# A decoder stack in FP32 on one core: two state slices added by transfer in six batches, or all four summed by TensorE

## What was changed

All eight batches take the form of batches 0 and 1: `SUMMED` is 4 everywhere, so that TensorE waits for the product (L584) itself and makes eight transposes in each unit, and the 96 transfers of the scan are not issued. GpSimd's order loses its 96 `S` entries; the other letters keep their sequence, and the orders of the other engines are as they were.

```diff
-SUMMED = (4, 4, 2, 2, 2, 2, 2, 2)
+SUMMED = (4, 4, 4, 4, 4, 4, 4, 4)
...
     "pool": (
-        "FFFGWWWSGFSWSWSSSSSSWWVSSSWSSSSSGSFWSWSSSSSSWWSVSSWSSSSSFSGSWSWSSSSWSWSVSSWSSSSSGSWSFWSSSSSWWSVSSSWSSSSSGFSWSW"
-        "SSSSSWWSVSSSWSSSSSGSSWWSSSSSSWWVSSSWSSSSGWWWWVWWVWWWWWW"
+        "FFFGWWWGFWWWWVWGFWWWWVWFGWWWWVWGWFWWWVWGFWWWWVWGWWWWVWGWWWWVWWVWWWWWW"
     ),
```

## The computation

```python
dA = jnp.exp(dt[..., None] * A)
dBx = dt[..., None] * Bm[:, :, None, :] * xc[..., None]

def step(h, inp):
    dAt, dBxt, Ct = inp
    h = dAt * h + dBxt
    y = jnp.einsum('bdn,bn->bd', h, Ct)      # sum over the 16 states
    return (h, y)
_, ys = lax.scan(step, h0, (jnp.moveaxis(dA, 1, 0), jnp.moveaxis(dBx, 1, 0), jnp.moveaxis(Cm, 1, 0)))
y = jnp.moveaxis(ys, 0, 1) + xc * D
out = y * jax.nn.silu(z) @ W_out
return out + residual
```

## Baseline

| | |
|---|---|
| median of 3 runs | 1268.45 us (1267.79 to 1273.7) |
| profiled execution | 1271.64 us, its span 1268.9 us |
| PE / DVE / ACT / POOL busy | 1103.8 / 1025.4 / 762.8 / 219.6 us |
| chain that ended last | PE 45%, DVE 28%, ACT 12%, issue 6%, POOL 5%, DMA 4% |
| the same chain from 230 to 1065 us | DMA scans<-scans 5.1%, PE bank L512 2.6% |
| L512 transposes | 640, of which 384 in batches 2 to 7 |
| L609 transfers | 96, 256 KB each, 0.88 us on POOL each, 3.3 us to landing (median) |
| rstd (L275) on POOL | 2.79 us at 603.97 us, just behind a transfer's start; 0.71 us at 602.27 us |

### Its profile

The page is one execution under the profiler, slowest core; times in us unless marked ns, Lnnn a source line. Parts: engine busy times, 40 slices in busy tenths (PEclk is TensorE's granted clock), DMA queues, the critical chain, the costliest instruction groups (busy, mean ns, idle before and its releaser), DMA issues.

```text
span 1268.9 us, 17417 instructions
## 1 busy us (share of the span) xinstructions
PE 1103.8 (87%) x6154; PEld 805.9 (64%) x6154; DVE 1025.4 (81%) x1690; ACT 762.8 (60%) x2010; POOL 219.6 (17%) x257
## 2 busy tenths in 40 slices
PE   5663887899898898979899989989998999999884
PEld 3533645576676576757677677667676777677663
DVE  3899998999889898989799988989988996433315
ACT  4462463676657766766678755775676666626624
POOL 0000200031322222211312031213212231010002
PEclk8775898999899999989999999999988999999998
DMA  5431001213232333323142233323152312000301
GB/s 203 145 119 56 34 35 38 85 37 75 48 91 76 73 68 83 95 51 68 34 121 64 54 68 83 88 51 76 28 141 62 75 34 63 2 1 10 131 1 66
DMA packets 41193, 86.70 MB, mean 68 GB/s; under 512 B 3737, under 2 KB 14970, under 8 KB 40466
## 3 DMA queue, kind: packets, MB, share of 16 engines
q1 hardware_dynamic: 27282, 60.42, 14.8%
q0 software_dynamic: 13824, 25.17, 11.4%
HBM read 54.38 MB, written 6.04 MB: 48 GB/s over the span
## 4 chain that ended last, share of the span: by engine, by line
PE 45%; DVE 28%; ACT 12%; issue 6%; POOL 5%; DMA 4%; ACTq 0%; DVEq 0%; SPq 0%; POOLq 0%
PE bank L292 14%; DVE scans L576 7%; DVE scans L584 4%; PE bank L1201 4%; PE bank L927 3%; DMA scans<-scans 3%; PE bank L1234 3%; PE bank L921 3%; PE bank L512 3%; PE bank L1210 3%; DVE conv L431 2%; ACT scans L541 2%; PE bank L692 2%; DVE scans L567 2%; PE bank L1143 2%
## 5 line engine op out<-in xcount | busy, mean ns | idle before, releaser
L541 ACT ACTIVATE scans<-dt,a_neg 128x255 f32<-128x255 f32 x512 | 225.2, 500 | 0.1
L609 POOL DMA_DIRECT2D scans<-scans x96 | 84.6, 881 | 512.6 <-DVE scans L584 512.4
L576 DVE TENSOR_TENSOR_SCAN scans<-scans 128x1024 f32<-128x1024 f32 x64 | 146.2, 2285 | 13.5 <-ACT scans L541 12.8
L584 DVE TENSOR_TENSOR scans<-scans,BC 128x1024 f32<-128x1024 f32 x128 | 155.9, 1218 | 0.1
L576 DVE TENSOR_TENSOR_SCAN scans<-scans,dBx_odd 128x1024 f32<-128x1024 f32 x64 | 146.2, 2285 | 9.2 <-ACT scans L541 9.2
L512 PE MATMUL bank<-ident,scans 128*128 128x128 f32 x640 | 105.3, 303 | 45.0 <-DVE scans L584 29.4
L1282 ACT ACTIVATE ya<-bank,nmax 128x256 f32<-128x256 f32 x256 | 117.9, 474 | 41.8 <-issue 23.5
L512 PEld LDWEIGHTS bank<-ident,scans 128*128 128x128 f32 x640 | 83.8, 156 | 70.0 <-DVE scans L584 35.2
L1336 DVE TENSOR_REDUCE nmax<-bank 128x2 f32<-128x512 f32 x128 | 83.6, 683 | 38.4 <-PE bank L1201 38.1
L1289 ACT ACTIVATE ya<-bank 128x512 f32<-128x512 f32 x128 | 73.3, 602 | 27.5 <-PE bank L1210 26.7
L1210 PE MATMUL bank<-ident,ya 128*128 128x128 f32 x512 | 76.1, 280 | 8.4 <-ACT ya L1282 8.4
(11 more groups left out here) (266 smaller groups left out, 2290.8 us busy)
## 6 DMA issues: line engine op xcount, KB each, us to landing
BC<-xpj_scratch SPq DMA_DIRECT2D x31, 1024.0 KB, 6.1
scans<-scans POOLq DMA_DIRECT2D x96, 256.0 KB, 3.3
xin<-in_x SPq DMA_DIRECT2D x8, 256.0 KB, 4.9
conv<-in_x SPq DMA_DIRECT2D x8, 256.0 KB, 3.3
out<-scans SPq DMA_DIRECT2D x8, 256.0 KB, 2.1
kept_x<-x SPq DMA_DIRECT2D x7, 256.0 KB, 3.0
kept_w<-wa SPq DMA_DIRECT2D x7, 256.0 KB, 2.0
BC<-kept_w SPq DMA_DIRECT2D x1, 1792.0 KB, 9.2
```

Source lines behind the costliest of these rows:

```text
L541: ins = act.activation(step[:, j, 1:S], dt[b % 2][:, c, 1:S], ACT.Exp, scale=a_neg[:, c, n:n + 1])
L576: dve.tensor_tensor_scan(H, H, flat(dBx[u % 2]), 0.0, ALU.mult, ALU.add).then_inc(s["a_scan"], 1)
L584: dve.tensor_tensor(H, H, Ch, ALU.mult).then_inc(s["a_hC"], 1)
L609: pool.dma_start(flat(H[:, 0:2, :]), flat(H[:, 2:4, :]), accum_op=ALU.add).then_inc(SUM_OF[(NU * b + u) % 3], 16)
```

## Timing with the edit

New time over old: 1.0111, so slower.

| | before | after |
|---|---|---|
| median | 1268.35 us (4 runs) | 1282.45 us (4 runs, 1281.98 to 1287.45) |
| ratio of after to before | | 1.0111, 95% interval 1.0074 to 1.0147 |
| span of the profiled execution | 1268.9 us | 1280.2 us |
| last gate transpose of the last batch starts | 1067.3 us | 1074.3 us |
| from there to the end | 201.6 us | 205.9 us |

What follows compares the result with a forecast made beforehand. From about 250 to 1065 us it took TensorE and VectorE, both near full and taking turns, as the bound. 25 us added less 20 gained, about 5 more, plus a little for delayed ScalarE buffers, gave 1275 us, range 1254 to 1292.

Steps and rivals of the forecast that it cites:

- The price of the added transposes: TensorE in the scans: four more transposes in each of 96 units, 0.44 us each unit, add 42 us.
- Six tenths of it: Of TensorE's added 42 us, 25 us lengthen the path, since fixed order and waits for ScalarE limit use of idle time.
- The removed transfers: Transfers between product and transposes go, ending TensorE's 19.7 us idle in ten places; about 20 us gained, 18 to 23.
- the scans' 19.8 us of waiting for ScalarE: Part of ScalarE's 52.7 us wait for transposes that reached the scans, held to lie largely where TensorE waited for transfers.
- GpSimd's 3 us from shorter norm steps: GpSimd loses 96 starts of 0.88 us, and norm steps behind them shorten; perhaps 3 us gained.
- The other side: Long transfers on the chain truly held the scans: 43 us gained against 21 added, 1247 us; faster by over 0.5%: 0.28.

## Review

### Why the prediction was right or wrong

The change removes 96 accumulating transfers inside SBUF and adds 384 transposes on TensorE. It made the kernel slower, 1268.35 to 1282.45 us. **The main cause is the added time on TensorE, which was already busy 768 of the 835 us from 230 to 1065 us, where the change acts; it cost 23 to 25 us, and the transfers' going gave back only 11 to 13.** With the transfers kept and the four transposes a unit added alone, the kernel took 1295.56 us beside 1270.31 us for the kernel before, 25.2 us more; without transfers in both, eight transposes against four cost 23.0 us. With no transfers and four more transposes in each unit, but ScalarE's buffer given back before them, it was still 1277.86 us, 18.4 us over the kernel with four transposes (1259.46 us), so it is the engine's time and not the later release that costs most.

The prediction said slower as the likeliest, 1275 us, and its range of 1254 to 1292 us held the time; its net was 5 to 7 us where 14.1 were measured. By its terms:

- **The price of the added transposes, 0.44 us a unit and 42 us in all: right.** A group of eight holds back what follows by 0.88 us, a group of four by 0.44 us.
- **Six tenths of it, 25 us, on the path: right in size** (23.0 and 25.2 us), with luck, as the share was taken and not worked out from rows. The reason given, that a fixed order makes only part of the idle time usable, is what the traces show: without transfers TensorE's idle time in the stretch of the scans fell from 58.4 us with four transposes to 45.9 us with eight, 12.5 us for 42 added. But a part of what did not come out was no slack at all: the profiled execution with eight spent less time at the lower clock level, 34.2 us against 51.1 us with four (each reckoned from windows of 5 us as twice what the granted clock lacks to 1.00). Half of the difference, some 8 us, is an estimate of what that gave back; the run that gave the buffer back early, with as many transposes, had 44.3 us, so the number of transposes alone does not set it.
- **The removed transfers, 20 us gained (18 to 23): mis-sized, the measured gain is about half.** The prediction took the 19.7 us that TensorE's weight loads stood idle for transfers as gained outright, "since the product is long done then". Measured with four transposes in both, the going of the transfers brought 10.9 us (0.99%, interval of that ratio 0.65 to 1.34%), and with eight in both 13.1 us of median. TensorE, set free from 15.6 us of waits, waited 7.4 us more elsewhere (its listed waits went from 66.5 to 58.3 us, 8.2 us net): at one transfer 3.66 us of waiting were followed, once gone, by 3.51 us of waiting for ScalarE's norm output. The prediction also held that the scans' 19.8 us of waiting for ScalarE lay largely in the same places as the transfers' waits. They did not go with them: without transfers, at four transposes, the scans still waited 20.2 us for ScalarE.
- **GpSimd's 3 us from shorter norm steps: not found.** The norm steps of GpSimd from 230 to 1065 us sum to 100.8 us before and 100.6 us after. A norm step (rstd) of 2.79 us stood behind a transfer's start, but in the changed kernel, which starts no transfers, three such steps still took 2.60 to 2.66 us.
- **The other side, 43 us gained against 21 added: wrong.** It held that the transfers' whole share of the chain, 43 us, would be gained and that half of the added transposes would fall into idle time. As a bound the 43 us held; as a gain they were four times the 10.9 us. Other paths ran close behind.
- **Not seen ahead: 4.3 us in the last 200 us**, where no instruction is changed. There the granted clock fell to 0.93 and 0.86 in two windows of 25 us in the profiled execution of the changed kernel, where the one before has 1.00. The stretch behind the last gate transposes took 205.9 us, and 201.6 us before. It does not come with eight transposes as such: with eight and the buffer given back early the stretch took 201.5 us, and with eight and the transfers kept 202.9. What triggers the fall was not found, nor how often it comes.

So the sum of 25 less 20 should have been 23 less 11, or 25 less 13 with the other order of steps. Both are 12 us, from the same four times, against the 1270.31 us that the kernel before took beside these runs; the 14.1 us are against its 1268.35 us beside the changed kernel.

### What to carry to other kernels

Work added to an engine that is busy 92% of a stretch came out at more than half its length (23 to 25 of 42 us), though that engine was on the chain for only 45%: price an added row by the start of what follows it, and count on little of the idle time. A wait that is taken away from an engine with a fixed order can return in part as a wait for another engine; follow two groups past it for the next input that was just in time. Here about half of the waiting time was gained; how much it is elsewhere these runs don't show. A share of the chain is a bound on a gain and not an estimate of it.

### What the runs showed of the hardware

**A transfer behind a large load.** In the kernel before, one transfer held TensorE for 3.66 us. It was started 0.32 us after a 1,024 KB load of another queue. Timeline of before, all engines, and the DMA view from 728 to 742 us (KB, us to landing):

```profile
730.06 0.37 SPq L483 DMA_DIRECT2D BC<-xpj_scratch  x1
730.38 0.86 POOL L609 DMA_DIRECT2D scans<-scans  x1 [3.59 <-DVE scans L584]
```

```profile
BC<-xpj_scratch SPq DMA_DIRECT2D x1, 1024.0 KB, 7.3
scans<-scans POOLq DMA_DIRECT2D x1, 256.0 KB, 8.4
```

It landed after 8.4 us where the median of 96 is 3.3 us, and the load took 7.3 us. The Trainium skill, page "DMA: Bandwidth & Descriptors", section "Queues, rings and completion order", has each DMA engine take turns, packet by packet, between the queues that have work; the trace agrees as far as both queues moved data in this window and both transfers took longer than their medians; in what turns, no run here shows. Without transfers the median of these loads was 5.3 us in place of 6.1 us. All 43 us of the transfers' share of the chain are six transfers of 5.2 to 8.4 us: five were started 0.3 to 1.2 us behind such a load and the sixth, of 5.2 us, stood among five other transfers. That the load in front made them long is argued from this and not tested; no run here moved a load.

**Transposes follow each other closely.** The median duration of one (FP32) is 273 ns, but eight hold back what follows by 0.88 us, 0.11 us each. The Trainium skill, page "TensorE: Matmul & The Clock Gate", section "Part 4: PE-mode transpose", gives about 275 ns for a 128x128 transpose inside a kernel; the trace agrees for the duration, and the time to count is the spacing. These figures are for a granted clock of 1.00. Behind the 3.66 us of waiting, at 738.86 us of the kernel before, four transposes held back what follows by 0.90 us in place of 0.44, at a granted clock of 0.50:

```profile
738.80:739.80 1.00, 0.94 (x5) 0.95 (x6) 0.90 (x6) 0.00 (x0) 0.00 (x0) 0.50 0.00 0
```

**The clock moved on a stretch that did not change.** Timeline of TensorE in after, at the first fall near the end:

```profile
1201.30 0.66 PE L1209 MATMUL bank<-ident,ya 128*128 128x128 f32 x4 [0.69 <-ACT ya L1281]
1202.21 0.97 PE L1209 MATMUL bank<-ident,ya 128*128 128x128 f32 x4 [0.25 <-ACT ya L1281]
1203.11 1.12 PE L1228 MATMUL bank<-ident,rs 128*64 128x128 f32 x8
1204.01 1.92 PE L1233 MATMUL bank<-ya,v 128*64 128x256 f32 x8
```

and the same instructions before:

```profile
1194.26 0.66 PE L1210 MATMUL bank<-ident,ya 128*128 128x128 f32 x4 [0.70 <-ACT ya L1282]
1195.17 0.66 PE L1210 MATMUL bank<-ident,ya 128*128 128x128 f32 x4 [0.25 <-ACT ya L1282]
1195.76 0.66 PE L1229 MATMUL bank<-ident,rs 128*64 128x128 f32 x8
1196.52 1.08 PE L1234 MATMUL bank<-ya,v 128*64 128x256 f32 x8
```

With the same waits ahead of them to 0.01 us, eight matmuls took 1.92 us in one and 1.08 us in the other, the 1.2 GHz level in place of 2.4. The same work in the same rhythm was granted a different clock, so a few microseconds of such a comparison can come from a place that the change never touches. It varies between executions of one kernel too: of 13 executions of the kernel before, the longest (1276.5 us) had a mean granted clock (TensorE's, over the whole execution) of 0.929, and the five at 0.936 or more took 1265.9 to 1270.1 us. Compare mean granted clocks before a difference of under 1% is put down to a mechanism.
